# Pairwise field interactions with 32 tiles turned so that the batch lies on the partitions

**Profiler page.** The page is one execution under the profiler, slowest core; times in us unless marked ns, Lnnn a source line. Parts: engine busy times, 40 slices in busy tenths (PEclk is TensorE's granted clock), DMA queues, the critical chain, the costliest instruction groups (busy, mean ns, idle before and its releaser), DMA issues.

```text
span 236.3 us, 3002 instructions
## 1 busy us (share of the span) xinstructions
PE 223.6 (95%) x1212; PEld 86.3 (37%) x1212; DVE 164.4 (70%) x181; ACT 35.8 (15%) x53; POOL 99.8 (42%) x108
## 2 busy tenths in 40 slices
PE   0799987999999999999999999999999999999995
PEld 0466532333333333333333333333332333333441
DVE  0899659487787887788788978787796777870000
ACT  2001350400310050000400002200000310000122
POOL 1777777777777777777777710000000000000000
PEclk9999999999999999999999999999999999999999
DMA  6999998111111111111111100000000000000000
GB/s 175 380 379 386 385 383 279 26 29 31 27 23 31 28 25 27 28 28 23 30 28 28 26 11 0 0 3 0 0 0 3 0 0 0 3 0 0 1 0 0
DMA packets 8933, 16.69 MB, mean 71 GB/s; under 512 B 2612, under 2 KB 3400, under 8 KB 8920
## 3 DMA queue, kind: packets, MB, share of 16 engines
q1 hardware_dynamic: 5304, 12.93, 15.2%
q0 software_dynamic: 3328, 3.41, 6.7%
q10 hardware_dynamic: 288, 0.17, 0.3%
HBM read 16.50 MB, written 0.00 MB: 70 GB/s over the span
## 4 chain that ended last, share of the span: by engine, by line
PE 81%; POOL 10%; DMA 4%; issue 3%; ACT 0%
PE u_ps L358 45%; PE z_ps L378 24%; POOL rows L230 10%; PE u_ps L386 6%; PE u_ps L420 3%; PE t_ps L343 3%; DMA rows<-in_tbl,idx 3%; DMA idx<-in_ids 2%; PE z_ps L375 0%; ACT h L280 0%; PE t_ps L428 0%; ACT y L283 0%
## 5 line engine op out<-in xcount | busy, mean ns | idle before, releaser
L320 DVE TENSOR_TENSOR prod<-u_ps,e_pair 128x1024 f32<-128x1024 f32 x112 | 129.9, 1217 | 33.0 <-PE u_ps L358 33.0
L358 PE MATMUL u_ps<-e_pair,w 64*128 64x512 f32 x496 | 115.4, 603 | 0.0
L230 POOL DMA_INDIRECT rows<-in_tbl,idx x104 | 99.6, 958 | 36.4 <-issue 31.4
L358 PEld LDWEIGHTS u_ps<-e_pair,w 64*128 64x128 f32 x496 | 44.9, 186 | 68.8 <-issue 42.9
L378 PE MATMUL z_ps<-prod,consts_sb 128*32 128x512 f32 x496 | 59.9, 599 | 0.0
L248 ACT COPY e_pair<-t_ps 128x512 f32<-128x512 f32 x14 | 8.2, 587 | 125.7 <-PE t_ps L343 121.8
L378 PEld LDWEIGHTS z_ps<-prod,consts_sb 128*32 128x32 f32 x496 | 12.8, 109 | 36.4 <-issue 18.4
L299 DVE TENSOR_SCALAR prod<-rows,consts_sb 128x512 f32<-128x512 int32 x48 | 20.5, 492 | 6.0 <-DMA consts_sb<-in_consts 6.0
L332 PE MATMUL u_ps<-prod,h 128*64 128x512 f32 x64 | 15.5, 635 | 7.5 <-DVE prod L299 7.5
L386 PE MATMUL u_ps<-z,w_sb 128*128 128x512 f32 x32 | 14.3, 599 | 0.0
L332 PEld LDWEIGHTS u_ps<-prod,h 128*64 128x64 f32 x64 | 9.2, 148 | 12.8 <-DMA h<-in_hot 7.4
(11 more groups left out here) (19 smaller groups left out, 20.2 us busy)
## 6 DMA issues: line engine op xcount, KB each, us to landing
w<-in_kp SPq DMA_DIRECT2D x14, 512.0 KB, 15.6
rows<-in_tbl,idx POOLq DMA_INDIRECT x104, 2.5
rows<-in_hot_ids SPq DMA_DIRECT2D x6, 256.0 KB, 5.9
h<-in_hot SPq DMA_DIRECT2D x3, 512.0 KB, 6.8
w_sb<-in_w SPq DMA_DIRECT2D x1, 1024.0 KB, 18.2
w<-in_kp SPq DMA_DIRECT2D x3, 256.0 KB, 9.7
w_sb<-in_w SPq DMA_DIRECT2D x1, 512.0 KB, 17.6
consts_sb<-in_consts ACTq DMA_DIRECT2D x1, 100.0 KB, 5.6
```

Of the source, the lines that this page charges most:

```text
L230: nc.gpsimd.indirect_dma_start(out=rows[:, k % ROW_SLOTS, t, c % 2, :], out_offset=None, in_=tables[order[c]], in_offset=bass.IndirectOffs ...
L320: nc.vector.tensor_tensor(made, have, e_pair[:, j:j + 1, :].broadcast_to([P, 2, B]), ALU.mult).then_inc(prod_done, 1)
L358: last = nc.tensor.matmul(u_ps[:, m % U_SLOTS, side, :], w[own, m, :], e_pair[own, c // 2, :], start=True, stop=True)
```

**Starting point.**

| | before |
|---|---|
| median of 3 runs | 238.62 us |
| profiled execution, time / span | 238.1 us / 236.3 us |
| TensorE busy | 223.6 us (95%) |
| VectorE busy | 164.4 us (70%) |
| ScalarE busy | 35.8 us (15%) |
| GpSimd busy | 99.8 us (42%), all before about 138 us |
| chain that ended last, TensorE's share | 81% |
| of it products L358 / sums L378 | 45% / 24% |

**Computes.**

```
e = stack([tbl_c[ids[:, c]] for c in range(32)], axis=1)        # 512 x 32 x 64
row, col = np.triu_indices(32, k=1)                             # 496 pairs
z = einsum('bni,oni,bno->bn', e[:, row], L0_rec_kernel, e[:, col])
h = concatenate([z, dense_ctx], axis=1)                         # 512 x (496 + 16)
h = maximum(h @ W_top1 + b_top1, 0)                             # 512 x 512
h = maximum(h @ W_top2 + b_top2, 0)                             # 512 x 256
y = h @ W_top3                                                  # 512 x 1
```

**Modification.** In blocks 10 to 15, eight groups of four tiles are replaced by four tiles each that hold one quarter of the batch (128 samples) on the partitions and the pairs of block k with eight fields of blocks 4 to 7 or 8 to 11 along the free axis. For these, TensorE has the embeddings as stationary operand and moves 512 columns of the weights; VectorE multiplies with the gathered rows as they were gathered, which are kept (`kept`). The sums over 64 elements then run along the free axis: in 20 tiles on ScalarE (16 activations that write out their sum), in 10 on GpSimd (six chained adds of halves), in 2 on VectorE (one reduction). They land in `z_rows_sb`, which is transposed after the last tile and copied out as the fourth bank of z; the matmuls with ones fill three banks. `prod` has ten slots in place of eight, bursts follow the count of units that wait, and the gathered rows have a place of their own for each block.

```diff
+KEPT = [range(4, 8), range(8, 12)]
+KEPT_BLOCKS = [k for blocks in KEPT for k in blocks]
+KEPT_FIELDS = 8
+SUM_BY = {
+    (10, 0): ["act", "act", "dve", "act"],
+    (11, 0): ["act", "act", "dve", "act"],
+    (12, 0): ["act", "act", "act", "act"],
+    (13, 0): ["act", "pool", "act", "pool"],
+    (14, 0): ["act", "pool", "act", "pool"],
+    (14, 1): ["act", "pool", "act", "pool"],
+    (15, 0): ["act", "pool", "act", "pool"],
+    (15, 1): ["act", "pool", "act", "pool"],
+}
+Z_AT = {group: 2 * KEPT_FIELDS * n for n, group in enumerate(SUM_BY)}
+def block_tiles(k):
+    sets = [n for b, n in SUM_BY if b == k]
+    columns = [j for j in range(k // 2 * 2) if not any(j in KEPT[n] for n in sets)]
+    columns += ["cross"] * (k % 2) + ["last"] * (k % 4 == 3)
+    in_rows = [("rows", n, t) for n in sets for t in range(BT)]
+    tiles = list(columns)
+    for n, tile in reversed(list(enumerate(in_rows))):
+        tiles.insert(n * len(columns) // (len(in_rows) + 3 * (k == NK - 1)), tile)
+    return tiles
...
+P_SLOTS = 10
...
+COLUMN_BANKS = BANKS - 1
 BANK_UNITS = P // 2
-assert 2 * NU + DENSE == BANKS * P
+assert 2 * NU + DENSE == COLUMN_BANKS * P
...
+    _last = FIRST[_k] - (6 if _k >= 12 else 1)
+    _m = FIRST[_k] - JUST_IN_TIME[_k] if _k in JUST_IN_TIME else max([m for m in BURSTS if m <= _last], default=-1)
...
+for _m in ROWS_SUM:
+    if ROWS_SUM[_m] == "act":
+        ACT_AHEAD[_m + 1].append(("rows", _m))
...
+        def slot_free(engine, m):
+            old = m - P_SLOTS
+            if old >= 0:
+                if IN_ROWS[old]:
+                    engine.wait_ge(rows_summed[ROWS_SUM[old]], ROWS_COUNT[old])
+                else:
+                    engine.wait_ge(summed, -(-FIRST_UNIT[old + 1] // GROUPS))
...
+            halves = 0
+            for m in ROWS_SUM:
+                if ROWS_SUM[m] == "pool":
+                    k, (_, n, t) = TILES[m]
+                    made = prod[:, m % P_SLOTS, :, :].rearrange("p s (r d) -> p (s r) d", d=D)
+                    pool.wait_ge(prod_done, m + 1)
+                    for half in (32, 16, 8, 4, 2):
+                        nc.gpsimd.tensor_tensor(made[:, :, 0:half], made[:, :, 0:half], made[:, :, half:2 * half],
+                                                ALU.add).then_inc(pool_added, 1)
+                        halves += 1
+                        pool.wait_ge(pool_added, halves)
+                    sums = z_rows_sb[:, t, Z_AT[k, n]:Z_AT[k, n] + 2 * KEPT_FIELDS]
+                    nc.gpsimd.tensor_tensor(sums, made[:, :, 0], made[:, :, 1],
+                                            ALU.add).then_inc(rows_summed["pool"], 1)
...
+            def sum_rows(m):
+                k, (_, n, t) = TILES[m]
+                act.wait_ge(prod_done, m + 1)
+                for side in range(2):
+                    for r in range(KEPT_FIELDS):
+                        z_at = Z_AT[k, n] + side * KEPT_FIELDS + r
+                        mine = prod[:, m % P_SLOTS, side, r * D:(r + 1) * D]
+                        last = nc.scalar.activation(mine, mine, ACT.Identity,
+                                                    accum_out=z_rows_sb[:, t, z_at:z_at + 1])
+                last.then_inc(rows_summed["act"], 1)
...
+                slot_free(dve, m)
...
+                if IN_ROWS[m]:
+                    _, n, t = j
+                    mine = kept[:, n, t:t + 1, :, :].rearrange("p t r d -> p t (r d)").broadcast_to([P, 2, B])
+                    nc.vector.tensor_tensor(made, have, mine, ALU.mult).then_inc(prod_done, 1)
+                    if ROWS_SUM[m] == "dve":
+                        dve.wait_ge(prod_done, m + 1)
+                        nc.vector.tensor_reduce(z_rows_sb[:, t, Z_AT[k, n]:Z_AT[k, n] + 2 * KEPT_FIELDS],
+                                                made.rearrange("p s (r d) -> p (s r) d", d=D),
+                                                mybir.AxisListType.X, ALU.add).then_inc(rows_summed["dve"], 1)
...
+                if IN_ROWS[m]:
+                    t = j[2]
+                    for side in range(2):
+                        own = slice(side * D, (side + 1) * D)
+                        last = nc.tensor.matmul(u_ps[:, m % U_SLOTS, side, :], e_pair[own, k, t * P:(t + 1) * P],
+                                                w[own, at:at + 4, :].rearrange("p m n -> p (m n)"),
+                                                start=True, stop=True)
...
+            for engine, n in ROWS_LAST.items():
+                pe.wait_ge(rows_summed[engine], n)
+            for t in range(BT):
+                last = nc.tensor.transpose(t_ps[:, t * P:(t + 1) * P], z_rows_sb[:, t, :], ident_sb)
+            last.then_inc(rows_turned, 1)
+            pe.wait_ge(bank_out, COLUMN_BANKS)
+            for n in range(H1 // P):
+                h1_part(COLUMN_BANKS - 1, n)
```

More of the change, by code:

```diff
@@ L32, in tile_units @@
     return [(side, 2 * k + side, (2 * j, 2 * j + 1)) for side in range(2)]
[L35 to L47, removed]
 HOT_BLOCKS = 3
@@ L51 @@
 HC = 8
-ID_SLOTS = [0, 1, 2, 8, 9, 10]
+PIECES = [(k, j) for k in range(NK)
+          for j in list(range(k // 2 * 2)) + ["cross"] * (k % 2) + ["last"] * (k % 4 == 3)]
+PIECE_AT = {piece: n for n, piece in enumerate(PIECES)}
+NW = len(PIECES)
+KEPT = [range(4, 8), range(8, 12)]
[11 more added lines that the diff above has]
+}
@@ new lines @@
+TILES = [(k, j) for k in range(NK) for j in block_tiles(k)]
+NT = len(TILES)
+FIRST = [sum(t[0] < k for t in TILES) for k in range(NK + 1)]
+IN_ROWS = [isinstance(j, tuple) for _, j in TILES]
+ROWS_SUM = {m: SUM_BY[TILES[m][0], TILES[m][1][1]][TILES[m][1][2]] for m in range(NT) if IN_ROWS[m]}
+ROWS_COUNT = {m: sum(ROWS_SUM[i] == ROWS_SUM[m] for i in ROWS_SUM if i <= m) for m in ROWS_SUM}
+ROWS_LAST = {e: sum(x == e for x in ROWS_SUM.values()) for e in ("act", "dve", "pool")}
+UNITS = [[] if IN_ROWS[m] else tile_units(k, j) for m, (k, j) in enumerate(TILES)]
@@ L54 @@
+FIRST_UNIT = [sum(map(len, UNITS[:m])) for m in range(NT + 1)]
+UNIT_AT = [(m, n) for m in range(NT) for n in range(len(UNITS[m]))]
+NU = FIRST_UNIT[NT]
+CHUNKS = [0, 4] + list(range(8, NW, 8)) + [NW]
+CHUNK_OF = [max(n for n, first in enumerate(CHUNKS) if first <= m) for m in range(NW)]
+P_SLOTS = 10
+U_SLOTS = 3
+OTHERS = [k for k in range(HOT_BLOCKS, NK) if k not in KEPT_BLOCKS]
+ID_KEPT, ID_OTHERS = KEPT[1], OTHERS[-2:]
 GROUPS, GROUP = 4, P // 4
 BANKS = 4
+COLUMN_BANKS = BANKS - 1
 BANK_UNITS = P // 2
-assert 2 * NU + DENSE == BANKS * P
+assert 2 * NU + DENSE == COLUMN_BANKS * P
@@ L60 @@
+assert len(SUM_BY) * 2 * KEPT_FIELDS == P
 BURST, BEHIND = 4, 1
@@ L68, in burst_stops @@
 def burst_stops():
-    stops, at = [], 0
+    stops, at, last = [], 0, -1
     for m in range(NT):
-        if m % BURST == BURST - 1:
-            stop = FIRST_UNIT[m - BEHIND] // GROUPS * GROUPS
+        stop = FIRST_UNIT[max(m - BEHIND, 0)] // GROUPS * GROUPS
+        if stop - at >= 2 * BURST and m - last >= BURST or m == BURST - 1:
             edge = (at // BANK_UNITS + 1) * BANK_UNITS
-            at = max(at, min(stop, edge))
+            at, last = min(stop, edge), m
         stops.append(at)
@@ L80 @@
 STOPS = burst_stops()
-BANK_FULL = [next(m for m in range(NT) if STOPS[m] >= BANK_UNITS * (q + 1)) for q in range(BANKS - 1)]
+BANK_FULL = [next(m for m in range(NT) if STOPS[m] >= BANK_UNITS * (q + 1)) for q in range(COLUMN_BANKS - 1)]
+BURSTS = [m for m in range(NT) if STOPS[m] > (STOPS[m - 1] if m else 0)]
 PE_AHEAD = [[] for _ in range(NT + 1)]
@@ L91 @@
 ACT_AHEAD[0] += [("whole", 0), ("whole", 1), ("mixed", 0), ("whole", 2)]
+JUST_IN_TIME = {7: 2, 8: 2, 9: 3, 10: 3, 11: 3}
 for _k in range(HOT_BLOCKS, NK):
-    _m = FIRST[_k] - 2 if _k in (7, 8) else FIRST[_k] // BURST * BURST - 1
+    _last = FIRST[_k] - (6 if _k >= 12 else 1)
+    _m = FIRST[_k] - JUST_IN_TIME[_k] if _k in JUST_IN_TIME else max([m for m in BURSTS if m <= _last], default=-1)
     if _m < 0:
@@ L120, in tower @@
         idx = sb("idx", [P, BT, F], i32)
-        rows = sb("rows", [P, ROW_SLOTS, BT, 2, D])
+        rows = sb("rows", [P, len(OTHERS), BT, 2, D])
+        kept = sb("kept", [P, len(KEPT), BT, KEPT_FIELDS, D])
+        z_rows_sb = sb("z_rows_sb", [P, BT, P])
         consts_sb = sb("consts_sb", [P, P + 2 * GROUP + HC])
@@ L125, in tower @@
         e_pair = sb("e_pair", [P, NK, B])
-        w = sb("w", [P, NT, P])
+        w = sb("w", [P, NW, P])
         mixed = sb("mixed", [P, 2, 2, B])
@@ L143, in tower @@
         hot_tables_sb = [h1[:, 0:2, :], h1[:, 2:4, :], h2[:]]
-        hot_id = [rows[:, s, :, :, :].rearrange("p t a d -> p (t a d)").bitcast(i32) for s in ID_SLOTS]
+        hot_id = [kept[:, 1, t, :, :].rearrange("p r d -> p (r d)").bitcast(i32) for t in range(BT)]
+        hot_id += [rows[:, OTHERS.index(k), :, :, :].rearrange("p t a d -> p (t a d)").bitcast(i32) for k in ID_OTHERS]
         hot_one = prod[:, 4:8, :, :]
@@ L169, in tower @@
         summed = sem("summed")
```

(76 more changed lines are left out.)

**After the run.** Run time stayed within half a per cent, up by 0.42%.

The kernel after takes 239.53 us (median of 20 runs, 238.37 to 241.61) beside 238.38 us before (20 runs). The ratio is 1.0042, 95% interval 1.0024 to 1.006: slower by about 1 us, and no gain. The profiled execution has a span of 237.8 us in place of 236.3.

A forecast was written before the change was run, and what follows sets the result against it. TensorE was taken to bound the kernel from about 94 to 211 us. The sum was 238.6 - 14.8 (sums removed) + 0.6 (transposes) + 4.4 (losses) = 228.8 us, range 224.5 to 235.5 us.

The forecast's parts named there:

- 0.6 us of transposes: At the end: four small transposes, as long as one block's 0.59 us; their 588 ns copy mostly hides behind matmuls.
- The removal: On TensorE's path: product matmuls of 32 tiles stay, their sums leave TensorE, 32 x 1.85/4 = 14.8 us.
- ScalarE's price: ScalarE's 20 row tiles: 0.24 us per 64-column activation, 3.9 us per tile, 78 us in all, beside some 11 us of copies.
- the way to a slower kernel: ScalarE: at 0.40 us per summing activation, last sums come near 235 us, time about 250 us; chance of slower 0.09.
- the term of 4 to 5 us for bursts, in-order copies and GpSimd's adds: Expected loss from bursts, copies in order behind ScalarE's sums, and GpSimd's chained adds: about 4 to 5 us.
- about level in the last two blocks: Blocks 14 and 15: VectorE's multiply 1.16 us per tile, TensorE 0.91 us per row tile; VectorE's two reductions add some 2.4 us.
- the guessed 4.4 us: The figure entered in the forecast's sum for the loss of about 4 to 5 us.

**Why the prediction was wrong.**

**What was forecast.** 228.8 us, between 224.5 and 235.5, against 238.6 before: 14.8 us of sums leave TensorE, 0.6 us of transposes come in, and some 4 to 5 us are lost to waits. The time after is 239.53 us. The main cause is the place of one copy in ScalarE's program: with the second bank of z copied ahead of two row tiles' sums, and nothing else changed, the kernel took 230.68 us, inside the range.

**The removal was right.** A product tile in rows costs TensorE the same 0.86 us as one in columns, and its sums are gone. With that copy ahead, and with half of VectorE's multiply in row tiles left out so that TensorE sets the pace, the kernel took 225.15 us, where 238.6 - 14.8 + 0.6 gives 224.4.

**ScalarE's price was right, and the way to a slower kernel was sought in the wrong place.** The estimate of 0.24 us for an activation of 64 columns was met (activations and their accumulator reads start in pairs every 0.24 us), and with it the 3.9 us per tile (3.8 measured). The prediction priced ScalarE by its sum over 100 us, found that it fits, and saw danger only if an activation took 0.40 us. The sum did fit: with 20 copies of 16 columns in place of 320 summing activations the kernel took 231.21 us, no less than with all sums and the bank ahead.

**The step that failed is the term of 4 to 5 us for bursts, in-order copies and GpSimd's adds.** The kind of loss was named, its size was guessed and not read from the order of the program; one in-order copy alone took 8.8 us (239.53 - 230.68). The second bank of z is full, at 143.5 us, while ScalarE is in the second of the four row tiles of block 12, and the copy stands behind the fourth. TensorE's next burst opens the third bank and cannot start before the copy. A wait was to be seen from the new task list and the forecast's own prices before any run: from the burst that fills the second bank to that next one TensorE has four tiles of 0.91 us, and ScalarE has at least two tiles of 3.9 us ahead of the copy, which makes a wait of about 4 us, as an estimate. It was 5.2 us, from 147.2 to 152.4.

**What the sum lacked: the clock.** In that wait, with TensorE idle, its granted clock went from 1.00 to 0.50 (from 2.4 to 1.2 GHz), and it stayed there until 159.5 us, so that a burst of sixteen sum instructions took 3.57 us in place of 1.85. With six matmuls that nothing reads put into the wait, the wait was as long (5.3 us), the clock stayed at 1.00, and the kernel took 236.42 us, 3.1 us less. The Trainium skill, "TensorE: Matmul & The Clock Gate", Part 1, says that the array drops to 1.2 GHz when it idles and comes back to 2.4 GHz after a busy stretch; the trace agrees, with 0.50 behind the wait and 0.99 to 1.00 from 159.5 us, when TensorE had been at work since 152.4.

**The rest of the gap is VectorE, a term that the sum put at nothing.** The prediction had called the two engines about level in the last two blocks and gave no time for it. VectorE needs 1.13 us per tile of either kind, and two reductions of 1.22 us were added to it, while a row tile leaves TensorE only 0.86 us of work. With half of the row tiles' multiply left out, beside the copy moved ahead, the time fell by another 5.5 us. Level by the sum is not level tile by tile: the sums come in bursts, and the trace shows VectorE idle behind a burst (1.34 us at 183.9 us) and TensorE at VectorE's 1.13 us per tile before the next one. So it is in part luck that the kernel with the copy ahead comes within 2 us of 228.8: what the runs show in place of the guessed 4.4 us is VectorE's 5.5. GpSimd's chained adds, 3.6 us per tile, appear as a wait in none of the chains.

**The account, in us.** 14.8 removed; 8.8 lost to the copy's place (239.53 - 230.68), of which about 3 are the clock; 5.5 to VectorE's pace; 0.4 to the transposes at the end. That is 14.7 of loss against 14.8, and the measured time is 1.15 above before, so about 1.2 us are missing from this sum. The traces show most of them: before the layers TensorE stands idle for 1.17 us until VectorE has made its last products, where the kernel before has no gap, and 0.90 us of that are left with half of the multiply left out, so they are not in the 5.5. Some 0.3 us stay open.

**What to carry to other kernels.**

When an engine that used to stand idle is given filler work, look for the short instruction in its program that another engine waits for, and put it ahead of the filler; that the work fits by its total says nothing about that instruction. Price such a wait from the order of both programs: how many filler tasks stand ahead of it, times their length, against the time at which the other engine comes to need it. And a wait of TensorE can cost more than its length, as 5.2 us here cost 8.8.

**What the runs showed of the hardware.**

- An activation with its sum written out shows as two instructions, 240 and 186 ns long, but pairs of them start every 0.24 us: in a tile of the kernel after the read starts 0.14 to 0.15 us behind its activation, and the next activation 0.09 to 0.10 us behind the read. What the sum adds to a plain activation of 64 columns no run here shows.
- An f32 matmul of 128 rows and 512 columns took 0.875 us (12 in 10.5 us), while a product tile made of two matmuls of 64 rows each takes 0.86 us: the two halves of the rows run side by side (in the trace of before their instructions start in pairs 7 ns apart, a pair every 0.43 us), and half a tile's time is not the price of one matmul.
- VectorE's multiply with one input from the matmul's output took 1215 to 1225 ns in each of the 32 row tiles, those beside GpSimd's adds in place (183.9 to 208.4 us) among them, and 1217 ns in the mean before the change. The Trainium skill, "SBUF — State Buffer", section "Who interferes with whom", lets such a multiply collide with GpSimd's reads when both its inputs lie in SBUF; here one does not, and the trace agrees that nothing is lost. The other case is shown by no run here.
- GpSimd's six halving adds on 1024 columns took 3.6 us per tile, from 1272 ns for the first to 218 ns for the last.
